# One written-out order of steps for five instruction streams, and 120 idle products on TensorE

### What does this kernel compute?

```python
# part A: modulated layer norm, then full attention over 512 tokens, 16 heads of 8, rotary parts
out = softmax(query @ key.T / scale) @ value @ Wo + bo      # then gate, residual, layer norm
# part B: 6 layers on x (512 x 128) with local attention, 16 heads of 64, window 32
for i in range(6):
    q, k, v = split(shift_tokens(x) @ Wqkv[i])
    q = rotary(l2norm(q) * qs[i]); k = rotary(l2norm(k) * ks[i])
    sim = where(mask, -big, 8 * q @ look_back(k).T)          # windows of 32, keys of this one and the last
    x = softmax(sim) @ look_back(v) @ Wo[i] + x
    a, gate = split(layernorm(x) @ W1[i] + b1[i])
    x = a * gelu(gate) @ W2[i] + b2[i] + x
```

### Which lines change?

The tables of places and the sort go away. Each engine's list is now a string with one letter a step, a letter for a kind, and the steps of a kind are taken in their natural order. In part B the same stretch of letters repeats in each layer. The steps, their counts and the PSUM rings stay; their order changes in places. A dot in TensorE's string stands for an idle product of 256 columns (the 128x128 identity as weights, the constants tile as data). It is put behind the wait for a free bank and ahead of the wait for the step's own data, and writes into the bank that the step will overwrite. A layer has 20 dots, the program 120. GpSimd's `clear` waits for the end of part A instead of for its last weighted sum.

```diff
-UNIT_A = 3.2
+WARM = 256
-PLACES_A = { ... }
-LAYER = 59.2
-PLACES = { ... }
+ORDER = dict(
+    tensor=(
+        "aaaaabaacdeeefeeeaagaahhahhiaaihhijaihkihkjikikjilikjikliklijkijkilikmiknoikjlpkijkilkjiklikjlikmikqlnio"
+        "kjpklkjkklqlmnorrprrsqtrruvr.wrvxswtxrxurvxr.wv.r..wst.y.....uv.ywvzwxAx.ByyCDzE..Arr.ByyDCzrArEs.Btr..C"
+        "ruDvr.wrv.Exswtxrxurvxr.wv.r..wst.y.....uv.ywvzwxAx.ByyCDzE..Arr.ByyDCzrArEs.Btr..CruDvr.wrv.Exswtxrxurv"
...
+    vector=(
...
+        "vDrwvErNtwMOrvNrOwvrwtrMNNvOOwvzwPNQNOODzEPQrrDzPrQEtrMrrvDrwvErNtwMOrvNrOwvrwtrMNNvOOwvzwPNQNOODzEPQrrD"
...
+# letters of part B: heads="r", square_sums="s", norms="t", norm_rows="u", scale="v", scores="w", values="x",
+# apply="y", product="z", token_major="A", feature_major="B", gate="C", up="D", down="E"
+def order(engine):
+    left = {kind: iter(steps_of(kind, engine)) for kind in KINDS}
+    return [next(left[kind]) for kind in map(KIND_OF.get, ORDER[engine].replace(".", ""))]
...
     def tensor(engine):
-        pe = Once(engine)
+        pe, warm = Once(engine), idle_before()
...
                     pe.wait_ge(*ring_.free(*step))
+            if kind == "heads":
+                bk = bank(k[0] % 2)
+                pe.wait_ge(s_turned, k[0] - 1)
+                pe.wait_ge(s_sq, k[0] - 1)
+            if kind == "scores":
+                bk = score_banks[:, 0, :]
+                pe.wait_ge(*end_a)
+                pe.wait_ge(s_sdiff, k[0])
+            if warm.get(step):
+                pe.wait_ge(s_small, 16)
+                for _ in range(warm[step]):
+                    engine.matmul(bk[:, 0:WARM], ident, small[:, 0:WARM], start=True, stop=True, skip_group_check=True)
...
             if kind == "heads":
-                pe.wait_ge(s_turned, h - 1)
-                pe.wait_ge(s_sq, h - 1)
...
             elif kind == "clear":
-                pool.wait_ge(s_weighted, NUA)
+                pool.wait_ge(*end_a)
```

More of the change, by code:

```diff
@@ L110, in free @@
         return self.empty(*self.order[k]) if k >= 0 else (self.filled, 0)
-UNIT_A = 3.2
+WARM = 256
 IDLE_A = ((256,), (128,), (), (256,), (256,), (), (), (256,), (), (), (), (128,))
[L116 to L144, removed]
-}
@@ L148 @@
-TAILS = ("peaks", "divide", "oT", "proj", "norm2", "rT")
+TAILS = ("peaks", "divide", "oT", "proj", "norm2", "rT")
+KINDS_A = ("idle", "silu", "mod", "gates", "norm", "normed", "hT", "ct", "rope", "qk", "parts", "v", "pack", "maxima",
+           "peaks", "exps", "weighted", "outputs", "divide", "oT", "proj", "norm2", "tokens", "normed2", "rT")
+KINDS = dict(
+    idle="a", mod="b", hT="c", ct="d", rope="e", v="f", gates="g", pack="h", maxima="i", peaks="j", exps="k",
+    weighted="l", divide="m", oT="n", proj="o", norm2="p", rT="q", heads="r", square_sums="s", norms="t",
+    norm_rows="u", scale="v", scores="w", values="x", apply="y", product="z", token_major="A",
+    feature_major="B", gate="C", up="D", down="E", write_out="F", norm="G", silu="H", normed="I", qk="J",
+    parts="K", normed2="L", norm_parts="M", prob_sums="N", blocks="O", statistics="P", scaled="Q", outputs="R",
+    tokens="S", clear_probs="T", fill="U", clear="V", rotate="W", weigh="X", load_constants="Y", load_after="Z",
+    load="0", swap="1", move="2", fetch="3",)
@@ new lines @@
+KIND_OF = {letter: kind for kind, letter in KINDS.items()}
+HALVES = ('apply', 'blocks', 'fetch', 'move', 'prob_sums', 'scale', 'scores', 'values', 'weigh')
+IN_TURN = {
+    "idle": dict(tensor=[(k,) for k in range(15)]),
+    "rope": dict(tensor=((1, 2), (1, 1), (1, 0), (0, 2), (0, 0), (0, 1)), vector=((1, 1), (1, 2), (1, 0), (0, 1),
+            (0, 2), (0, 0))),
+    "qk": dict(vector=((1,), (0,))),
+    "parts": dict(vector=((1,), (0,)), scalar=((1,), (0,))),
+    "pack": dict(tensor=((1, 0), (1, 1), (0, 0), (1, 3), (0, 1), (1, 2), (0, 2), (0, 3)), scalar=((1, 0), (1, 1),
+            (0, 0), (1, 3), (0, 1), (1, 2), (0, 2), (0, 3))),
+}
@@ new lines @@
+ORDER = dict(
[3 more added lines that the diff above has]
+        "ruDvr.wrv.Exswtxrxurvxr.wv.r..wst.y.....uv.ywvzwxAx.ByyCDzE..Arr.ByyDCzrArEs.Btr..CruDvr.wrv.Exswtxrxurv"
+        "xr.wv.r..wst.y.....uv.ywvzwxAx.ByyCDzE..Arr.ByyDCzrArEs.Btr..CruDvr.wrv.Exswtxrxurvxr.wv.r..wst.y.....uv"
+        ".ywvzwxAx.ByyCDzE..Arr.ByyDCzrArEs.Btr..CruDvr.wrv.Exswtxrxurvxr.wv.r..wst.y.....uv.ywvzwxAx.ByyCDzE..Ar"
+        "r.ByyDCzrArEs.Btr..CruDvr.wrv.Exswtxrxurvxr.wv.r..wst.y.....uv.ywvzwxAx.ByyCDzE..A.ByyDCzAE.B..CFD.EFF"),
+    vector=(
+        "GHIbeeeJfeeKeJKgiiiiiijiiiijiiiiijiiijiiiiiijiiijiimiioijiiiijiiijipjLiiimiiojiiijpLmorrprLtrMrrvrwvrNtw"
+        "MOrvNrOwvrwtrMNNvOOwvzwPNQNOODzEPQrrDzPrQEtrMrrvDrwvErNtwMOrvNrOwvrwtrMNNvOOwvzwPNQNOODzEPQrrDzPrQEtrMrr"
+        "vDrwvErNtwMOrvNrOwvrwtrMNNvOOwvzwPNQNOODzEPQrrDzPrQEtrMrrvDrwvErNtwMOrvNrOwvrwtrMNNvOOwvzwPNQNOODzEPQrrD"
+        "zPrQEtrMrrvDrwvErNtwMOrvNrOwvrwtrMNNvOOwvzwPNQNOODzEPQrrDzPrQEtrMrrvDrwvErNtwMOrvNrOwvrwtrMNNvOOwvzwPNQN"
+        "OODzEPQDzPQEFDFEF"),
+    scalar=(
+        "bcdKKhhhhhhhkkhkkkkkkkkkkkkkkkkRkknkkkkSkkkkkkkkkkRkkqnkkkkkSkkkkkkkqRnrrSrrsqtrruTrrwstrxxuwrrrswxtywxu"
+        "ywxxwByyCBryryCrrsBtrruCrrwstrxxuwrrrswxtywxuywxxwByyCBryryCrrsBtrruCrrwstrxxuwrrrswxtywxuywxxwByyCBryry"
+        "CrrsBtrruCrrwstrxxuwrrrswxtywxuywxxwByyCBryryCrrsBtrruCrrwstrxxuwrrrswxtywxuywxxwByyCBryryCrrsBtrruCrrws"
+        "trxxuwrrrswxtywxuywxxwByyCByyCBCFFF"),
+    gpsimd=(
+        "GUpppVWWWWXWNXWWxNxWXXWWNNWWXXPNNPPWWWWXWNXWWxNxWXXWWNNWWXXPNNPPWWWWXWNXWWxNxWXXWWNNWWXXPNNPPWWWWXWNXWWx"
+        "NxWXXWWNNWWXXPNNPPWWWWXWNXWWxNxWXXWWNNWWXXPNNPPWWWWXWNXWWxNxWXXWWNNWWXXPNNPP"),
+    sync=(
+        "YZZ00111123x21x31x2x23302x2x33111123x21x31x2x233Z02x2x33111123x21x31x2x233Z02x2x33111123x21x31x2x233Z02x"
+        "2x33111123x21x31x2x233Z2x2x33111123x21x31x2x2332x2x33FFF"),
+)
@@ new lines, in steps_of @@
+def steps_of(kind, engine):
+    if kind in IN_TURN:
+        return [(kind,) + step for step in IN_TURN[kind].get(engine, ())]
+    if kind in ("maxima", "exps"):
+        return [(kind, u, k) for u in range(NUA) for k in range(AG // 2 if engine == "tensor" else AG)]
+    if kind in ("peaks", "weighted"):
+        return [(kind, u) for u in range(NUA)]
+    if kind in ("outputs", "divide", "oT", "proj", "norm2", "tokens", "normed2", "rT"):
+        return [(kind, t) for t in range(ST)]
+    if kind in ("silu", "mod", "gates", "norm", "normed", "hT", "ct", "v", "fill", "clear", "clear_probs", "load_constants"):
+        return [(kind,)]
+    if kind in ("load", "load_after"):
+        return [(kind, i) for i in range(DEPTH)]
+    if kind == "write_out":
+        return [(kind, f) for f in range(NCH - ST, NCH)]
+    if kind == "swap":
+        return [(kind, h) for h in range(0, 4 * NCH, 2)]
+    if (kind, engine) == ("values", "gpsimd"):
+        return [(kind, n) for n in range(2 * NCH) if n // 2 % ST == 0]
+    each = 4 if kind in ("heads", "rotate") else 2 if kind in HALVES else 1
+    return [(kind, k) for k in range(each * NCH)]
@@ L151, in pair, with idle_before @@
+def order(engine):
+    left = {kind: iter(steps_of(kind, engine)) for kind in KINDS}
+    return [next(left[kind]) for kind in map(KIND_OF.get, ORDER[engine].replace(".", ""))]
+def idle_before():
+    found, left, n = {}, {kind: iter(steps_of(kind, "tensor")) for kind in KINDS}, 0
+    for letter in ORDER["tensor"]:
+        if letter == ".":
+            n += 1
+        else:
+            step = next(left[KIND_OF[letter]])
+            found[step], n = n, 0
+    return found
 def pair(step):
@@ L153, in pair @@
     return 2 * step[2], 2 * step[2] + 1
[L156 to L186, removed]
@@ L237, in order_b @@
[L237 to L256, removed]
-    for f in range(NCH):
-        i, t = chunk(f)
-        for kind, places in PLACES.items():
-            if engine in places and (kind != "write_out" or i == DEPTH - 1):
-                times = places[engine][t]
-                for k, place in enumerate(times):
-                    each = {"swap": 2 * k + 4 * f}.get(kind, len(times) * f + k)
-                    put(max(i * LAYER + place, TAIL if kind == "values" else 0.0), kind, each)
-    return in_turn(timed)
@@ L268, in in_turn @@
-def in_turn(timed):
-    places = {}
-    for place, _, step in timed:
-        places.setdefault(step[0], []).append(place)
-    places = {kind: iter(sorted(p)) for kind, p in places.items()}
-    return [(place, step) for place, _, step in sorted(
-        (next(places[step[0]]), n, step) for n, (_, _, step) in enumerate(sorted(timed, key=lambda p: p[2])))]
-def order(engine):
-    first = [(place - A_END, step) for place, step in (order_a(engine) if engine != "sync" else [])]
-    return [step for _, step in sorted(first + order_b(engine), key=lambda p: p[0])]
@@ L412, in build @@
     plan = {engine: order(engine) for engine in ("tensor", "vector", "scalar", "gpsimd", "sync")}
-    kinds_a = set(PLACES_A)
+    kinds_a = set(KINDS_A)
```

(4 more changed lines are left out.)

### What does the profiler show before the change?

One profiled execution on the slowest core, in us unless ns is written; L12 is line 12 of the kernel. 1 busy time (PEld: TensorE's weight loads), 2 busy tenths in 40 slices (PEclk: granted clock), 3 DMA queues, 4 the chain that ended last, 5 costly groups with the idle time before them and its releaser, 6 DMA issues.

```text
span 497.4 us, 15101 instructions; the slowest of 8 cores (480.4 to 497.4 us)
## 1 busy us (share of the span) xinstructions
PE 424.1 (85%) x6350; PEld 329.6 (66%) x6350; DVE 353.6 (71%) x810; ACT 210.9 (42%) x426; POOL 187.0 (38%) x196
## 2 busy tenths in 40 slices
PE   7999899788798887989879898898988889988684
PEld 4447676576667776677766787666876568766573
DVE  2458654158886798867988579877699766997543
ACT  1146453335234653346533455334454344633321
POOL 3000010026652257532575224663237542565400
PEclk9899655569899999999999899889999999989797
DMA  7960000012555376453654535545266452244520
GB/s 186 298 204 3 1 2 1 1 53 76 181 163 160 110 215 199 149 166 114 222 192 149 160 106 213 197 137 170 78 221 229 139 168 88 88 148 138 158 60 16
DMA packets 43503, 66.61 MB, mean 134 GB/s; under 512 B 4590, under 2 KB 22892, under 8 KB 42668
## 3 DMA queue, kind: packets, MB, share of 16 engines
q1 hardware_dynamic: 42860, 64.63, 40.1%
q10 hardware_dynamic: 576, 1.02, 0.7%
HBM read 28.48 MB, written 9.63 MB: 77 GB/s over the span
## 4 chain that ended last, share of the span: by engine, by line
PE 48%; DVE 26%; DMA 11%; SPq 5%; issue 5%; ACT 3%; POOL 1%; DVEq 0%; ACTq 0%; POOLq 0%
DVE turned L933 7%; PE psum L741 7%; PE psum L668 7%; PE psum L767 5%; DMA v<-v 5%; PE psum L631 4%; PE psum L751 4%; DMA pxT<-scratch 3%; PE psum L726 3%; PE psum L532 3%; SPq L1363 3%; PE psum L616 2%; PE psum L677 2%; PE psum L599 2%; DVE r_in L1045 2%
## 5 line engine op out<-in xcount | busy, mean ns | idle before, releaser
L933 DVE SCALAR_TENSOR_TENSOR turned<-psum,small,tabs 128x512 f32<-128x512 f32 x144 | 100.6, 741 | 14.7 <-ACT sq L1164 14.5
L668 PE MATMUL psum<-r_in,wqkv 128*128 128x128 f32 x576 | 85.3, 297 | 8.0 <-DVE turned L933 4.4
L668 PEld LDWEIGHTS psum<-r_in,wqkv 128*128 128x128 f32 x576 | 75.5, 205 | 20.6 <-DVE r_in L1045 8.7
L1283 POOL TENSOR_TENSOR qT<-turned,swapped 128x512 f32<-128x512 f32 x36 | 46.7, 1296 | 72.7 <-DMA swapped<-turned 72.6
L1164 ACT ACTIVATE sq<-psum 128x512 f32<-128x512 f32 x72 | 42.7, 593 | 53.3 <-PE psum L668 52.8
L1290 POOL TENSOR_TENSOR sdiff<-sdiff,rqs 128x512 f32<-128x512 f32 x36 | 37.6, 1044 | 60.2 <-DVE sdiff L984 60.2
L741 PE MATMUL psum<-pxT,v 128*64 128x64 f32 x1152 | 44.8, 236 | 14.7 <-DMA v<-v 7.1
L741 PEld LDWEIGHTS psum<-pxT,v 128*64 128x64 f32 x1152 | 40.1, 148 | 23.0 <-issue 9.5
L1283 POOL TENSOR_TENSOR keys_raw<-turned,swapped 128x512 f32<-128x512 f32 x36 | 45.9, 1275 | 0.0
L879 DVE TENSOR_REDUCE peaks<-psum 128x1 f32<-128x512 f32 x48 | 31.3, 685 | 16.7 <-PE psum L599 16.7
L1295 POOL TENSOR_TENSOR px<-px,rd 128x512 f32<-128x512 f32 x36 | 37.7, 1048 | 13.2 <-DVE rd L990 13.1
(11 more groups left out here) (149 smaller groups left out, 731.6 us busy)
## 6 DMA issues: line engine op xcount, KB each, us to landing
swapped<-turned SPq DMA_DIRECT2D x72, 256.0 KB, 2.5
wqkv<-in_wqkv SPq DMA_DIRECT2D x6, 1536.0 KB, 7.9
scratch<-pt SPq DMA_DIRECT2D x36, 256.0 KB, 2.6
pxT<-scratch SPq DMA_DIRECT2D x72, 128.0 KB, 2.9
v<-v SPq DMA_DIRECT2D x36, 192.0 KB, 2.8
wo<-in_wo SPq DMA_DIRECT2D x6, 512.0 KB
w<-in_w SPq DMA_DIRECT2D x6, 341.0 KB
v<-v SPq DMA_DIRECT2D x24, 64.0 KB, 2.1
```

The source lines that it names most:

```text
L668: m = engine.matmul(bank(h % 2)[:, m_ * P:(m_ + 1) * P], wqkv[:, i % 2, which, c0:c0 + P], shifted(r_in, t), start=True, stop=True)
L933: engine.scalar_tensor_tensor(out=turned[:, h % NROT, part, :, :], in0=x_, scalar=vec(("ks" if which else "qs", i)), in1=tab, op0=ALU.mult ...
L1283: engine.tensor_tensor(into, turned[:, h % NROT, 0, :, :], swapped[:, h % NSWAP, :, :], ALU.add).then_inc(s_rot, 1)
```

### How fast was the old version?

| | before |
|---|---|
| time, median of 2 runs | 512.91 us (507.49 and 518.33) |
| profiled execution: time | 499.15 us |
| profiled execution: span of the slowest core | 497.4 us |
| spans of the 8 cores | 480.4 to 497.4 us |
| PE, DVE, ACT, POOL busy | 85%, 71%, 42%, 38% |
| DMA traffic | 66.61 MB, 134 GB/s mean |
| PE, DVE, DMA in the chain that ended last | 48%, 26%, 11% |

### What happened to the run time?

The kernel now needs 14.5% more time.

The changed kernel is slower: 569.27 us median (561.77 to 573.21, 11 runs) against 508.01 us (492.05 to 518.33, 10 runs) for the kernel before. The ratio is 1.1455, with a 95% interval from 1.1306 to 1.1604.

A forecast was written before the change was run, and what follows sets the result against it. TensorE was taken as part B's tightest engine but not full (50.91 of 59 us), so order and clock decide a layer's length. From 512.9 us: -6 order, +6 idle products, -10 clock, giving 503 us, range 486 to 520.

The forecast's parts named there:

- The order of part B: Part B's layers: the same three chunks overlap, few steps change places; gain 1 us a layer, 6 us in all.
- The idle products: TensorE in part B: 20 products a layer, 8.2 us; an eighth misses the waits, costing 1 us a layer, 6 us.
- The clock: TensorE in part B: the dots may give back about 10 us of the 17 us between two cores.
- The strongest way to a slower kernel: Part B: dots fall beside moved waits, TensorE bounds; 3 us a layer, about 525 us; slower by over 2%: chance 0.17.

### Why was the prediction wrong?

It forecast 503 us, from 486 to 520, and the kernel takes 569 us. The sum was 6 us gained from the order, 6 us lost to the idle products and 10 us won from the clock.

**The order of part B, said to change little and to give 6 us: this is the step that failed.** It looked at TensorE's steps and never at the DMA queue's. The places of the weights' two loads in the queue moved. In the kernel before, the next weights are loaded among the first swaps of the next layer, when no fetch is due. In the changed one they stand just ahead of the last chunk's move of its probabilities to scratch, on which TensorE's last `apply` steps hang. The move landed after 9.9 us instead of a median of 2.6, and TensorE stood idle for 6.1 us at that place. Of the 10 us by which a layer is shorter with the loads put back and a full clock, 5 to 6 us are busy time that the lower clock of 0.91 to 0.93 had added; the rest is idle time. The proof is in both directions. The changed kernel with only the loads put back takes 538.2 us instead of 569.3, and the kernel before with only the loads moved takes 552.4 us instead of 513.2. **The loads' place is the main cause: 31 of about 60 us taken away, 39 us when added alone.** Without the idle products it is worth less, 565.5 against 547.7 us, 18 us.

**The rest of the order costs too, and isn't the gain of 6 us either, but how much depends on the loads.** With the loads put back and the idle products taken out, only orders differ from the kernel before, and it took 547.7 us against 513.2: 35 us more. With the loads late in both, the new order without products took 565.5 us and the old one 552.4: 13 us, of which 4 us lie in part B (454 against 450 us, medians of eight cores). At the same granted clock, 0.95, a layer takes as long in the new order without products (63.8 to 65.4 us) as in the old (62.2 to 65.8 us). So most of this share goes together with a lower clock: in that kernel it was 0.840 to 0.894 over the cores, in the kernel before 0.904 to 0.949. A trace shows where the new order waits: for the inverse norms that VectorE refines, 39.1 us over the span and up to 3.5 us at a time, 7.6 us and up to 1.3 us in the kernel before. That this wait brings the clock down was seen in one layer and was not tried by itself. With the loads put back, the products in and part A's old order too, the time was 538.5 us, against 538.2 us without that order: no gain.

**The idle products, sized at 8.2 us of TensorE a layer, of which 1 us would show.** The size came out near, by luck. At full clock a layer kept PE busy for 52.9 us in the kernel before and for 60.1 us with the products in, 7.2 us more. But the row it was read from had two records for each product (eight records, four products), and they ran partly at half clock (502 ns a record, against a median of 379 ns in the changed kernel); the two errors cancel. The 6 us of loss forecast for them can't be told from nothing: without them the changed kernel took 565.5 us against 569.3, less than the runs spread. They lie in waits.

**The clock, forecast to give 10 us over the kernel before: this step failed as well.** The granted clock of the changed kernel was 0.874 to 0.913, below the 0.904 to 0.949 of the kernel before. With the loads put back it was 0.899 to 0.936, still not above. What the products do is hold the clock in the new order: with the loads put back, the kernel with them took 538.2 us, without them 547.7 us at 0.840 to 0.894, about 10 us, with ranges that overlap. Nor was the gain there to be had. The 17 us between core 1 and core 4 of the kernel before were read as what the clock costs in part B. But part B's first product of the heads starts at 84.4 us on core 1 and at 100.2 us on core 4, and from there to the end they take 396.0 and 397.2 us, both at a clock of 0.95. So 16 of the 17 us lie ahead of it, where no dot stands.

The strongest way to a slower kernel was said to be dots that fall beside the waits, about 525 us by adding 3 us a layer. (Six layers of 62.1 us instead of 59 give 531 us; 525 us keeps the 6 us won from the order in the sum.) The side was right, but not the mechanism: no dot was at fault.

By medians the parts add up to 56 us, but their sizes depend on the order in which they are added. Other orders first, then products, then loads: 35 - 10 + 31. Loads first, then other orders, then products: 39 + 13 + 4. The changed kernel lies 61 us above the kernel before; the two chips' medians of before, 508 and 513 us, make up the difference.

Why a move is slow behind a load isn't settled, but its distance from the load counts: it took 7.7 to 10.3 us when issued 0.4 to 1.2 us behind the 1,536 KB of the weights of q, k and v (wqkv), and 4.8 to 6.9 us at 2.4 to 2.9 us behind them in the same queue. The 1,024 KB of the other weights ahead of wqkv add little: in the kernel before with its loads moved late, the move took 7.3 to 11.1 us behind wqkv alone and 7.4 to 11.0 us behind both. In the layer that was read, wqkv took 10.0 us from 243.00 us on, and the move landed at 253.4 us, just behind it. With the loads issued from ScalarE's queue, the largest landing over the cores fell from 10.3 to 8.2 us, but the move was now issued 3.2 us behind the load, and one queue gave 4.9 to 7.8 us at 2.9 us. The issues held ScalarE up for 3.3 us and the time stayed at 569.1 us; a second queue at the old distance wasn't tried. The Trainium skill, page "DMA: Bandwidth & Descriptors", section "Queues, rings and completion order", says that an SDMA engine takes turns between its queue rows packet by packet, and that the two issuing queues are rings on the same 16 engines. By that rule a second queue should let the move in between the load's packets without freeing the engines of them. The landings of 5.5 and 5.8 us in the layer that was read, between the 2.6 and the 9.9, don't contradict it, but they don't bear it out either, as one queue gave as short ones at nearly that distance.

### What carries over to other kernels?

When every list of a kernel is rewritten, compare the DMA queue's order first: a prefetch that nobody reads for a layer can stand anywhere but just ahead of small transfers with an immediate reader. Price added work by what one of it adds to the busy time (a product of 256 columns was two records in the trace here), and judge fillers by the time of a layer: 38.5 us of added busy time made the kernel 4 us longer, within its spread, where the engine waited anyway. When two cores that do the same work differ, cut their spans by stage before the difference is put down to one: here 16 of 17 us lay in the stage that the change didn't fill. And a cause's price in microseconds holds for the rest as it stands: the loads' place was worth 39, 31 or 18 us.

### What did the runs show of the hardware?

- A transfer of 256 KB to DRAM that lands after 2.1 to 2.6 us in the median took 7.7 to 10.3 us (eight cores, changed kernel) when issued 0.4 to 1.2 us behind a 1,536 KB load in one queue, and 4.8 to 6.9 us at 2.4 to 2.9 us behind it. Behind 1,024 KB in five loads alone it took 3.4 to 4.9 us. With the 1,536 KB load in ScalarE's queue, 3.2 us ahead, it took 5.4 to 8.2 us.
- Where TensorE has waits of some microseconds, the granted clock goes with them: with the loads put back, mean clocks of 0.840 to 0.894 without the idle products and 0.899 to 0.936 with them, and the wait for the inverse norms 39.1 against 18.7 us.
- In part A the granted clock fell to half (0.50) and stayed there for tens of us: from 60 to 105 us on core 4 of the kernel before, from 40 to 100 us on core 0 of the changed one, with TensorE busy for 8.4 to 10 of each 10 us in the latter and 6.3 to 10 in the former. Its start differs by tens of us between cores with the same program (core 1 of the kernel before still had 0.99 from 70 to 80 us). That may be part of why ten runs of the kernel before spread over 5%; it wasn't tried.
